# A LayerNorm moved from the attention loop to the head of each FFN window, and its apply done by VectorE alone from PSUM

### What does this kernel compute?

```python
def _layernorm(x, axis=-1, eps=1e-5):
    m = jnp.mean(x, axis=axis, keepdims=True)
    v = jnp.var(x, axis=axis, keepdims=True)
    return (x - m) / jnp.sqrt(v + eps)

# attention on (b, 2048, 1024), 16 heads of 64
qf = relu(q @ Wf + bf); kf = relu(k @ Wf + bf)
kv = einsum('blhf,blhd->bhfd', kf, v)
out = einsum('blhf,bhfd->blhd', qf, kv) / max(einsum('blhf,bhf->blh', qf, kf.sum(1)), 1e-6)
attn = out @ Wo + bo

# FFN, 1024 -> 4096 -> 4096 -> 4096 -> 1024, ternary weights with a scale per output
h = silu(tlin(x, w1_w, w1_s)) * tlin(x, w2_w, w2_s)
h = gelu(tlin(h, h1_w, h1_s)); h = gelu(tlin(h, h2_w, h2_s))
ffn = tlin(h, w3_w, w3_s)

x = x + _layernorm(attn(_layernorm(x)))     # LN1 inside, LN2 outside
x = x + _layernorm(ffn(_layernorm(x)))      # LN3 inside, LN4 outside
```

### What was edited?

LN3 is taken out of the second attention loop together with its HBM buffer, and is done at the head of each FFN window on the two tiles of xp_hbm, loaded there as float32. The apply of all LayerNorms is done by VectorE for all chunks and reads the broadcast from PSUM.

```diff
-        ("xnw", [128, win_tiles * 4096], BF16, B0 + NHC * W * 2),
+        ("xnw", [128, win_tiles * 4096], BF16,
+         B0 + NHC * W * 2 + win_tiles * 16 * KB),
...
     pe_bc = p.c["pe"]
     p.w("V", "pe", pe_bc)
-    p.vcopy(t["lrbc"][:, :], ps[bm][:, :])
-    p.vcopy(t["lmrbc"][:, :], ps[bs][:, :])
-    bank_consumed(bm)
-    bank_consumed(bs)
-    ve_bcs = p.c["ve"]
-    p.w("G", "ve", ve_bcs)
     apply_ck = []
     for ic in range(NCH):
         srcm = src_f32[ic] if src_f32 is not None else src_bf[ic]
-        if ic % 2 == 0:
-            p.tt(t["ltmp"][:, :], srcm, t["lrbc"][:, :], ALU.mult)
-            if x_add is None:
-                p.tt(dst[ic], t["ltmp"][:, :], t["lmrbc"][:, :], ALU.subtract)
-            else:
-                p.tt(t["ltmp2"][:, :], t["ltmp"][:, :], t["lmrbc"][:, :], ALU.subtract)
-                p.tt(dst[ic], t["ltmp2"][:, :], x_add[ic], ALU.add)
-            apply_ck.append(("ve", p.c["ve"]))
+        p.tt(t["ltmp"][:, :], srcm, ps[bm][:, :], ALU.mult)
+        if x_add is None:
+            p.tt(dst[ic], t["ltmp"][:, :], ps[bs][:, :], ALU.subtract)
         else:
-            p.gtt(t["ltmp3"][:, :], srcm, t["lrbc"][:, :], ALU.mult)
-            if x_add is None:
-                p.gtt(dst[ic], t["ltmp3"][:, :], t["lmrbc"][:, :], ALU.subtract)
-            else:
-                p.gtt(t["vsb2"][:, :], t["ltmp3"][:, :], t["lmrbc"][:, :], ALU.subtract)
-                p.gtt(dst[ic], t["vsb2"][:, :], x_add[ic], ALU.add)
-            apply_ck.append(("gp", p.c["gp"]))
+            p.tt(t["ltmp2"][:, :], t["ltmp"][:, :], ps[bs][:, :], ALU.subtract)
+            p.tt(dst[ic], t["ltmp2"][:, :], x_add[ic], ALU.add)
+        apply_ck.append(("ve", p.c["ve"]))
     st["ltmp_ve"] = p.c["ve"]
-    st["l3_gp"] = p.c["gp"]
+    bank_consumed(bm)
+    bank_consumed(bs)
...
-        p.w("V", "dxn", p.c["dxn"])
-        p.w("G", "dxn", p.c["dxn"])
...
-        p.w("S", "ve", ve_xp)
-        p.w("S", "gp", gp_xp)
-        p.w("S", "pe", sn2["pe_stats"])
-        sq3_ck = []
-        for ic in range(NCH):
-            p.act(t["z"][:, ic * TT:(ic + 1) * TT], xpl[ic], AF.Copy)
-            p.act(t["sq"][:, ic * TT:(ic + 1) * TT], xpl[ic], AF.Square)
-            sq3_ck.append(("se", p.c["se"]))
-        zl2 = [t["z"][:, ic * TT:(ic + 1) * TT] for ic in range(NCH)]
-        xnl = [t["xa"][:, ic * TT:(ic + 1) * TT] for ic in range(NCH)]
-        ln_fm(p, st, bank_wait, bank_consumed, xpl, zl2, xnl, (2, 3),
-              sq_ck=sq3_ck, warm_bank=0)
-        p.w("Y", "ve", p.c["ve"])
-        p.w("Y", "gp", p.c["gp"])
-        p.dma("Y", dr["xn_hbm"][s, tile], t["xa"][:, :], "dxn")
...
     _barrier(p, engines="VS", dma=("dout", "dxr"))
     p.w("Y", "pe", p.c["pe"])
-    p.w("Y", "dxn", p.c["dxn"])
+    p.w("Y", "ve", p.c["ve"])
+    p.w("Y", "se", p.c["se"])
+    p.w("Y", "dsp", p.c["dsp"])
     for ti in range(win_tiles):
-        p.dma("Y", t["xnw"][:, ti * 4096:(ti + 1) * 4096],
-              dr["xn_hbm"][s, w * win_tiles + ti], "dxnr")
-    dxnr_val = p.c["dxnr"]
-    p.w("T", "dxnr", dxnr_val)
+        p.dma("Y", t["xpr"][:, ti * 4096:(ti + 1) * 4096],
+              dr["xp_hbm"][s, w * win_tiles + ti], "dxr")
+    dxr0 = p.c["dxr"]
+
+    for ti in range(win_tiles):
+        xpl3 = [t["xpr"][:, ti * 4096 + ic * TT: ti * 4096 + (ic + 1) * TT]
+                for ic in range(NCH)]
+        p.w("S", "dxr", dxr0)
+        p.w("S", "pe", st["sq_last_pe"])
+        sq3_ck = []
+        x1bf = [t["a"][:, ic * TT:(ic + 1) * TT] for ic in range(NCH)]
+        for ic in range(NCH):
+            p.act(x1bf[ic], xpl3[ic], AF.Copy)
+            p.act(t["sq"][:, ic * TT:(ic + 1) * TT], xpl3[ic], AF.Square)
+            sq3_ck.append(("se", p.c["se"]))
+        xnl = [t["xnw"][:, ti * 4096 + ic * TT: ti * 4096 + (ic + 1) * TT]
+               for ic in range(NCH)]
+        ln_fm(p, st, bank_wait, bank_consumed, xpl3, x1bf, xnl, (2, 3),
+              sq_ck=sq3_ck, warm_bank=0)
+    ve_xnw = p.c["ve"]
+    p.w("T", "ve", ve_xnw)
```

More of the change, by code:

```diff
@@ L173, in build_program @@
                                   kind="Internal")
-    dr["xn_hbm"] = nc.dram_tensor("xn_hbm", [nseq, seq_tiles, 128, 4096], BF16,
-                                  kind="Internal")
     ARENA = 206 * KB
@@ L241, in build_program @@
     sem_names = ["pe", "ve", "se", "gp", "dcon", "dwA", "dwB", "dbf",
-                 "dxa", "dxb", "dw0", "dw1", "dsp", "dxr", "dout", "dxn", "dxnr"]
+                 "dxa", "dxb", "dw0", "dw1", "dsp", "dxr", "dout"]
     stack = contextlib.ExitStack()
```

### What does the profiler show before the change?

One profiled execution on the slowest core, in us unless ns is written; L12 is line 12 of the kernel. 1 busy time (PEld: TensorE's weight loads), 2 busy tenths in 40 slices (PEclk: granted clock), 3 DMA queues, 4 the chain that ended last, 5 costly groups with the idle time before them and its releaser, 6 DMA issues.

```text
span 8413.1 us, 128767 instructions; the slowest of 8 cores (8392.4 to 8413.1 us)
## 1 busy us (share of the span) xinstructions
PE 6527.5 (78%) x52848; PEld 3036.6 (36%) x52848; DVE 2256.6 (27%) x2760; ACT 1763.4 (21%) x2717; POOL 771.5 (9%) x778
## 2 busy tenths in 40 slices
PE   5855546799996669999758555467999966699997
PEld 2311112344543235555323111123555523344553
DVE  2355543210002330100223555432000023300012
ACT  1211213211111331111112112132111113211111
POOL 1122110000001000000111221100000010000001
PEclk8877768899998889999878777688999978899998
DMA  3221012244443224444331110122444432244443
GB/s 67 45 46 33 18 35 41 56 77 75 78 82 75 54 46 76 77 75 79 72 76 46 45 32 19 35 51 51 77 75 78 95 70 41 52 79 74 79 76 76
DMA packets 106686, 511.84 MB, mean 61 GB/s; under 512 B 7616, under 2 KB 24192, under 8 KB 56960
## 3 DMA queue, kind: packets, MB, share of 16 engines
q0 software_dynamic: 76544, 402.95, 26.7%
q1 hardware_dynamic: 29568, 100.67, 3.3%
HBM read 864.50 MB, written 41.94 MB: 108 GB/s over the span
## 4 chain that ended last, share of the span: by engine, by line
PE 61%; DVE 15%; ACT 8%; DMA 8%; issue 4%; POOL 4%; DVEq 0%; ACTq 0%; POOLq 0%; SPq 0%
PE psb L77 50%; ACT ltmp L88 5%; DVE ltmp L99 5%; DMA wc<-w_t 4%; PE psb L79 4%; PE psb L72 4%; PE psb L56 3%; DVE normsb L127 3%; DVE a L113 1%; POOL ltmp L64 1%; DMA xbf<-x 1%; DVE xa L99 1%; ACT sq L88 1%; DMA xnw<-xn_hbm 1%; POOL vsb L64 1%
## 5 line engine op out<-in xcount | busy, mean ns | idle before, releaser
L77 PE MATMUL psb<-a,wc 64*128 64x512 bf16 x10240 | 2225.4, 378 | 50.5 <-DMA wc<-h_t 28.8
L79 PE MATMUL psb<-a,wc 64*128 64x512 bf16 x10240 | 2225.6, 378 | 0.0
L99 DVE TENSOR_TENSOR ltmp<-ltmp,psb 128x512 f32<-128x512 f32 x1024 | 704.0, 687 | 4293.8 <-ACT ltmp L88 4287.9
L77 PE MATMUL psb<-b,wc 64*128 64x512 bf16 x8192 | 1775.0, 377 | 12.0 <-ACT b L88 12.0
L79 PE MATMUL psb<-b,wc 64*128 64x512 bf16 x8192 | 1775.1, 377 | 0.0
L88 ACT ACTIVATE ltmp<-psb 128x512 f32<-128x512 f32 x1216 | 727.4, 598 | 3938.7 <-PE psb L79 3476.9
L77 PE MATMUL psb<-xnw,wc 64*128 64x512 bf16 x4096 | 985.8, 394 | 685.8 <-DMA wc<-w_t 403.2
L77 PEld LDWEIGHTS psb<-a,wc 64*128 64x128 bf16 x10240 | 965.2, 94 | 1146.2 <-issue 72.0
L72 PE MATMUL psb<-warm,onestat 128*1 128x512 bf16 x1952 | 606.7, 464 | 702.5 <-ACT sq L88 295.7
L77 PEld LDWEIGHTS psb<-b,wc 64*128 64x128 bf16 x8192 | 771.4, 94 | 873.7 <-issue 21.5
L79 PE MATMUL psb<-xnw,wc 64*128 64x512 bf16 x4096 | 989.0, 395 | 0.0
(11 more groups left out here) (109 smaller groups left out, 4219.7 us busy)
## 6 DMA issues: line engine op xcount, KB each, us to landing
wc<-h_t POOLq DMA_DIRECT2D x256, 1024.0 KB, 8.4
wc<-w_t POOLq DMA_DIRECT2D x96, 1024.0 KB, 10.2
xb<-x SPq DMA_DIRECT2D x16, 2048.0 KB, 10.6
xbf<-x POOLq DMA_DIRECT2D x16, 1024.0 KB, 9.6
xp_hbm<-xp SPq DMA_DIRECT2D x8, 2048.0 KB, 9.9
xpr<-xp_hbm SPq DMA_DIRECT2D x8, 2048.0 KB, 16.2
out<-outt SPq DMA_DIRECT2D x8, 2048.0 KB, 7.7
xn_hbm<-xa SPq DMA_DIRECT2D x8, 1024.0 KB, 3.9
```

Of the source, the lines that this page charges most:

```text
L77: self.h.matmul(outA, lhsT[0:64, :], rhs[0:64, :], start=start, stop=stop, tile_position=(0, 0))
L79: ins = self.h.matmul(outB, lhsT[64:128, :], rhs[64:128, :], start=start, stop=stop, tile_position=(64, 0))
L99: ins = self.h.tensor_tensor(out, in0, in1, op)
```

### How fast was the old version?

| | before |
|---|---|
| time, median of 2 runs | 8435.77 us (8432.72 to 8438.82) |
| the profiled execution: time, span | 8414.64 us, 8413.1 us |
| cores | 8392.4 to 8413.1 us |
| PE busy | 6527.5 us (78%) |
| DVE busy | 2256.6 us (27%) |
| ACT busy | 1763.4 us (21%) |
| POOL busy | 771.5 us (9%) |
| chain that ended last | PE 61%, DVE 15%, ACT 8%, DMA 8%, issue 4%, POOL 4% |
| an LN3 in the chain (from 5375.71): casts and squares on ACT, 16 operations | 5375.71 to 5387.19 |
| its last warm-ups and sums on PE | 5387.33 to 5391.60 |
| its statistics to the broadcast | 5391.76 to 5399.11 |
| its copies and apply, ended by POOL | 5399.27 to 5413.48 |

### What happened to the run time?

Faster: a run takes 1.7% less time than it did.

The changed kernel is faster by 1.7%: the ratio of its times to those of the kernel before is 0.9826, with a 95% interval of 0.9785 to 0.9866. So a gain just over 2% is not ruled out. Those were four of the kernel after, 8267.61, 8270.27, 8270.92 and 8332.32 us, and five of the kernel before, 8416.97 to 8438.82 us; without the 8332.32 the ratio would be 0.981.

A forecast was written before the change was run, and what follows sets the result against it. Serial LayerNorm chains, not TensorE's throughput, were taken to set the time. 55 us from the apply plus 255 in the loop minus 156 at the heads gave 154 us gained, about 8280; predicted 8278 us, range 8225 to 8345.

The forecast's parts named there:

- 55 us for the apply: All LayerNorms: VectorE alone without copies saves 1.9 us in 16 of them and 1.5 us in another 16.
- 99 for the move: LN3 from attention loop to FFN window heads: 255 us gained in the loop, 156 us given back at the heads.
- the 24.6 us loads: Second window's head: 77 us of new work replaces the 24.6 us load and 2 us of issue.
- what the early issue is worth: Weight loads: GpSimd, free to issue early, takes their traffic off the new loads; may give a little more, no figure.
- the cost of the pair of LN3's: Each window's head: 12 + 4 + 8 + 12.7 us, plus 20 for the second under the first's apply: 57 us.
- 42.5 us go from each of six tiles: Attention loop, first three tiles per sequence: next tile's squares and sums fit under the apply; 255 us gained.
- The heads give back 156 us: FFN window heads: 87 us in place of 58.7 in first windows, 77 in place of 24.6 and 2 in second.
- The way to be slower: Window heads: no overlap (+64 us), 49 us for 4 MB (+120 us), lower TensorE clock: some 8460 us; slower 0.02.

### Why was the prediction nearly right on the sum and wrong on its parts?

The main cause of the measured outcome is the new apply, more than the move of LN3. The new apply alone took 8296.7 us against 8419.1 for the kernel before on the same chip, 122 us less; the move alone took 8364.5 us, 55 us less. Adding the move to the new apply brought only some 26 to 29 us more (8267.6 to 8270.9 us, in another session). Of the 122 us, 60 lie in the LayerNorms, and 55 at the window heads, where GpSimd, out of the apply, issues the first weight slices earlier.

I had forecast 8278 us, a gain of 1.9%, made of 55 us for the apply and 99 for the move. The measured 1.7% lies close, and the span fell by 144.4 us against 154. That is in part luck. The sum gave the move the credit for the 24.6 us loads that it removes, and the new apply alone had already halved them; the wait for two banks, below, took some 46 us from the move. Two steps failed: what the early issue is worth, and the cost of the pair of LN3's. The compared executions, 8267.61 to 8332.32 us, lie in my range of 8225 to 8345; the median over all, 8591.55 us, lies outside it, and that of the kernel before moved in the same way, from 8435.77 to 8634.58 us, so the change does not account for it.

- **The apply is set by GpSimd and the copies, 1.5 to 1.9 us in each LayerNorm.** Right in the sum. With the new apply alone, loops and LN4's fell by 60 us, with 38 of the 40 LayerNorms in them. Spread over the stages it fits less well: the eight LN4's gained 1.0 us each, where 1.9 was forecast, and loop 1 with the first tile fell by 29 us where its 12 LayerNorms account for some 19. That part stays unisolated; the granted clock there was 0.78 before and 0.80 to 0.81 after, which goes with it. Taking GpSimd out and keeping the copies left these stages unchanged, so of the two the copies were the gain. But GpSimd's half was worth nothing only because the two engines slowed each other: with GpSimd kept and only VectorE reading from PSUM, these stages fell by 105 us.
- **GpSimd free to issue weight loads early takes their traffic off the new loads and "may give a little more".** This step failed, in size and in kind. It was left out of the sum, and issuing the first two weight slices of each window early, with both engines still in the apply, took 8361.6 us against 8416.5, 55 us less, as much as the whole term of the apply. Before, GpSimd issued them at 2715.45 us, behind its last odd chunk and 0.7 us before the load of xnw that TensorE waited for; that load then took 24.6 us, and 12.0 us with the slices out of its way. The prediction read the 24.6 us as the price of a load and not as a sign of another transfer. In the changed kernel the early issue hardly shortens the new loads: they took 12.3 to 17.1 us, and 13.4 to 18.9 with the move alone, where the slices go out only after the pair. What it saves there is a wait for the weights themselves: with the move alone TensorE waited 13.3 to 16.9 us at each head after the pair, 58 us in all, and 0.5 us with the new apply. The sum had put that wait at nothing without a reason, and it came out so only because GpSimd was free.
- **42.5 us go from each of six tiles (255 us), as the next tile's squares and sums fit under the apply.** Right. The three tiles fell by 269.9 us in all; from the new apply alone to the kernel after by 246.8, and with the move alone by 257.1.
- **The pair of LN3's at a window's head costs 57 us, the second only 20.** Wrong, and the term of the sum with the largest error: it took 67.9 to 69.6 us, 47 us more over four heads. The count of engine work was right, but the apply now reads the broadcast in PSUM to its end, so the banks are held 11 us longer than with the copies, and the second LN3's warm-ups and sums stand behind a wait for the same two banks. TensorE idled 13.1 us there. With other banks for the second the pair took 56.8 to 57.7 us and the kernel 8218.4, 49 us less.
- **The heads give back 156 us.** They gave back 176.5. The pairs took 47 us more than forecast; against that, the loads and the stores were cheaper than my bounds: 12.9 to 17.7 us for two loads instead of 19, and 7.0 us for the store instead of 9.9.
- **The way to be slower: no overlap, loads at 49 us, a lower clock.** The overlap of the pair was indeed partly lost, 10 to 12.5 us of the 16 us per head that I had set for that, but the loads took 12.9 to 17.7 us, with no weight slices beside them, and the mean granted clock rose from 0.879 to 0.887 on the slowest core.

Nothing of this makes the move bad: with the bank wait gone it is worth 78 us on top of the new apply (8296.7 to 8218.4), nearer to the 99 forecast. Each of these times rests on one execution, and the runs do not show why the loads at the heads differ among themselves, by up to 5 us.

### What carries over to other kernels?

An engine that both computes and issues transfers sets by its program order when those transfers start. When work is taken off it, list what it will now issue earlier and what that no longer collides with, and put a number on it: here it was 55 us of the new apply's 122. When an operand is left in PSUM instead of being copied out, ask who waits for that bank next; here a copy cost 0.8 us and bought the bank's early release. Before you take the length of a transfer in the chain as its price, ask what ran beside it.

### What did the runs show of the hardware?

Two engines that shared elementwise work evenly, both from SBUF, took as long as one. By the means of each kind of operation, VectorE's tensor_tensor of 128x512 with both operands in SBUF took 0.69 us alone and 1.26 to 1.46 beside GpSimd, whose multiplications and subtractions took 1.41 to 1.46. With one of VectorE's operands in PSUM it stayed at 0.69 us beside GpSimd, whose multiplications and subtractions then took 1.15 to 1.22 us. Letting VectorE's half of the work read the broadcast from PSUM, with GpSimd's half and the copies kept, took the kernel before from 8416.5 to 8306.9 us. The Trainium skill, SBUF — State Buffer, section "SBUF: two separate sides", says that VectorE and GpSimd take turns at a shared pair of ports as an exclusive lock, and that a VectorE operation with two SBUF inputs needs it against a GpSimd operation that reads SBUF; these runs agree in both directions, 1.26 to 1.46 us with two SBUF operands and 0.69 with one.

Undisturbed by such a clash, GpSimd took 1.15 us for what VectorE did in 0.69, 1.7 times as long. The Trainium skill, GPSIMD Engine Reference, section "Engine selection", puts two-input elementwise work on GpSimd at about twice VectorE's time; the operations of this kernel, with float32 and bf16 operands, lie a little below that.
